# One table with x, K and V, own rows gathered whole, and 24 of 114 value slots weighed by ScalarE

**Trace summary.** The page is one execution under the profiler, slowest core; times in us unless marked ns, Lnnn a source line. Parts: engine busy times, 40 slices in busy tenths (PEclk is TensorE's granted clock), DMA queues, the critical chain, the costliest instruction groups (busy, mean ns, idle before and its releaser), DMA issues. The chain is left out here.

```text
span 515.5 us, 5410 instructions
## 1 busy us (share of the span) xinstructions
PE 403.9 (78%) x1568; PEld 233.0 (45%) x1582; DVE 317.4 (62%) x801; ACT 164.6 (32%) x481; POOL 237.3 (46%) x226
## 2 busy tenths in 40 slices
PE   5989999969989998787699229488697792299970
PEld 2334443323334443364457117366475571177660
DVE  1116043251521436777998999698986974999930
ACT  2222222211223320033235103435355361223680
POOL 2000000000056025775068778788787777787320
PEclk9989999988989999799799759979899898679996
DMA  9999999999999999999996503897678784767010
GB/s 294 402 413 403 404 413 410 350 364 409 407 409 355 370 394 412 404 407 407 405 348 216 176 7 96 268 308 229 215 239 273 238 301 168 240 187 251 27 40 14
DMA packets 55119, 150.46 MB, mean 292 GB/s; under 512 B 14942, under 2 KB 20062, under 8 KB 55088
## 3 DMA queue, kind: packets, MB, share of 16 engines
q1 hardware_dynamic: 25376, 69.35, 35.2%
q0 software_dynamic: 20640, 59.90, 34.3%
q10 hardware_dynamic: 9072, 20.84, 10.4%
HBM read 137.64 MB, written 21.25 MB: 308 GB/s over the span
## 5 line engine op out<-in xcount | busy, mean ns | idle before, releaser
L469 POOL DMA_INDIRECT arena<-kv_table,near x114 | 126.2, 1107 | 61.2 <-issue 33.2
L545 PE MATMUL bank<-w,xT 128*128 128x512 f32 x256 | 118.5, 607 | 1.5 <-DMA w<-in_L_gnn_Wks_dram 1.5
L598 PE MATMUL bank<-ident,arena 128*128 128x128 f32 x456 | 65.6, 303 | 59.3 <-DVE arena L1042 59.1
L433 POOL DMA_INDIRECT order_table<-rec,rank x32 | 33.0, 1031 | 150.2 <-DVE rank L948 140.8
L598 PEld LDWEIGHTS bank<-ident,arena 128*128 128x128 f32 x456 | 59.2, 158 | 66.8 <-issue 62.4
L996 DVE TENSOR_TENSOR row<-arena,bank 128x1024 f32<-128x1024 f32 (+5 forms) x34 | 65.8, 1936 | 20.3 <-DMA arena<-kv_table,near 14.7
L521 PE MATMUL bank<-arena,digit 128*128 128x512 bf16 x242 | 65.6, 410 | 12.0 <-DVE arena L861 11.3
L861 DVE TENSOR_TENSOR arena<-arena,ident 128x128 f32<-128x128 f32 x32 | 9.3, 290 | 105.2 <-DMA arena<-in_adj_dram 105.2
L583 PE MATMUL bank<-w,xT 128*128 128x512 f32 x128 | 67.2, 651 | 5.5 <-DVE lg L1027 4.5
L545 PEld LDWEIGHTS bank<-w,xT 128*128 128x128 f32 x256 | 47.9, 197 | 50.3 <-issue 49.8
L1042 DVE TENSOR_TENSOR arena<-arena,pr 128x1536 f32<-128x1536 f32 (+2 forms) x48 | 67.0, 1424 | 1.1
(11 more groups left out here) (87 smaller groups left out, 338.7 us busy)
## 6 DMA issues: line engine op xcount, KB each, us to landing
arena<-in_adj_dram SPq DMA_DIRECT2D x128, 512.0 KB, 18.9
kv_table<-row ACTq DMA_DIRECT2D x32, 512.0 KB, 7.5
row_x<-in_x_dram ACTq DMA_DIRECT2D x31, 128.0 KB, 7.0
arena<-kv_table,near POOLq DMA_INDIRECT x114, 5.5
w<-in_L_gnn_Wks_dram SPq DMA_DIRECT2D x2, 256.0 KB, 4.1
w<-in_L_gnn_Wvs_dram SPq DMA_DIRECT2D x2, 256.0 KB, 5.0
w<-in_L_gnn_Wqs_dram SPq DMA_DIRECT2D x2, 256.0 KB, 17.7
wo_sb<-in_L_gnn_Wo_dram SPq DMA_DIRECT2D x1, 512.0 KB, 7.4
```

The costliest lines, as they stand in the source:

```text
L433: nc.gpsimd.indirect_dma_start(order[:, :], bass.IndirectOffsetOnAxis(ap=rank[:, i:i + 1], axis=0), rec[:, i, :], None).then_inc(order_out ...
L469: nc.gpsimd.indirect_dma_start(gathered(t)[:, a, :], None, kv[:, :], bass.IndirectOffsetOnAxis(ap=near[:, place, 1 + a:2 + a], axis=0), bo ...
L545: last = nc.tensor.matmul(banks[KV + 2 * (n % 2) + j][:], xT[:, n % 2, c, :], w[:, c, j * HK:(j + 1) * HK], start=(c == 0), stop=(c == DC ...
L598: last = nc.tensor.matmul(banks[OT_PS[t % 2]][:, k * P:(k + 1) * P], v[:, a, HK + k * P:HK + (k + 1) * P], ident[:], start=(a == 0 and k = ...
```

**Starting point.**

| what | value |
|---|---|
| time, median of 3 runs | 516.01 us (515.53 to 519.65) |
| the profiled execution's own time | 517.27 us |
| its span | 515.5 us |
| TensorE matmul busy | 403.9 us (78%) |
| VectorE busy | 317.4 us (62%) |
| ScalarE busy | 164.6 us (32%) |
| GpSimd busy | 237.3 us (46%) |
| DMA, 0 to 264 us | busy share 1.02, 390 GB/s |
| VectorE, TensorE, ScalarE busy, 0 to 264 us | 117.4, 231.5, 65.9 us |

**Reference program.**

```python
adj = jnp.maximum(adjacency_matrix, jnp.eye(n))
keys = jnp.einsum('nj,hjk->hnk', node_matrix, Wks)
queries = jnp.einsum('nj,hjk->hnk', node_matrix, Wqs)
values = jnp.einsum('nj,hjk->hnk', node_matrix, Wvs)
atts = jnp.einsum('hqk,hmk->hqm', queries, keys) / key_dim ** 0.5
atts = atts - 1e+16 * (1.0 - adj)[None, :, :]
atts = jax.nn.softmax(atts, axis=-1)
y = jnp.einsum('hqm,hmk,hko->qo', atts, values, Wo)
out = _layernorm(x + y, axis=-1)
```

**Patch.** The K and V table becomes one table of x, K and V, 1280 numbers in a row. Eight transfers copy x into it. The own node is taken out of the neighbour list (the diagonal is multiplied by zero instead of set to one) and is always slot 0; from tile 4 on its x, K and V come with one gather of the whole row. The other slots gather K and V alone, through a view of the table in pieces of 256 numbers. The rooms for gathered rows are laid out anew in one space. In tiles with 3 or more slots ScalarE weighs the last one to three slots head by head (24 of 114). TensorE asks for the query one step later, from a copy of x transposed that is kept, and adds x to the result from that copy.

```diff
+    WIDE = 2 * HK + D
+    SHARE = [c // 4 if c > 3 else c // 3 for c in CAP]
-    kv = nc.dram_tensor("kv_table", (N, 2 * HK), fp32, kind="Internal").ap()
+    kvx = nc.dram_tensor("kvx_table", (N, WIDE), fp32, kind="Internal").ap()
...
+        pieces = kvx.rearrange("n (a d) -> (n a) d", d=D)
...
+            for c in range(X_COPIES):
+                pool.wait_ge(xT_ps, 3 * c + 1)
+                part = slice(c * N // X_COPIES, (c + 1) * N // X_COPIES)
+                nc.gpsimd.dma_start(x_rows[part, :], x[part, :]).then_inc(x_copied, 16)
             write_order(0)
             read_order(0)
...
+            pool.wait_ge(x_copied, 16 * X_COPIES)
+            for b in range(4):
+                pool.wait_ge(rows_out[b], 16 * (T // 4))
+
+            def fetch_self(t):
+
+                own_kv = bass.IndirectOffsetOnAxis(ap=rec[:, ORDER[t], 0:1], axis=0)
+                own = bass.IndirectOffsetOnAxis(ap=near[:, ORDER[t], 0:1], axis=0)
...
+                if t < X_FIRST:
+                    nc.gpsimd.indirect_dma_start(gathered(t)[:, 0, :], None, pieces, own_kv).then_inc(self_in[t % RING], 16)
+                else:
+                    nc.gpsimd.indirect_dma_start(with_x(t), None, kvx[:, :], own).then_inc(self_in[t % RING], 16)
+
+            def fetch_others(t):
+
+                for a in range(1, CAP[t]):
+                    nc.gpsimd.indirect_dma_start(gathered(t)[:, a, :], None, pieces,
+                                                 bass.IndirectOffsetOnAxis(ap=rec[:, ORDER[t], a:a + 1], axis=0),
+                                                 bounds_check=N * WIDE // D - 1, oob_is_err=False).then_inc(kv_in[t % RING], 16)
...
+            fetch_self(0)
             for t in range(T + LAG):
+                if t + 1 < T and t + 1 != GT:
+                    fetch_self(t + 1)
                 if t < T:
-                    fetch(t)
-                while asked <= ahead(t):
-                    fetch_x(asked)
-                    asked += 1
+                    fetch_others(t)
+                if t + 1 == GT:
+                    fetch_self(GT)
...
                 for a in range(CAP[t]):
-                    if a % WEIGHED == 0:
+                    if a >= CAP[t] - SHARE[t]:
+                        pe.wait_ge(weighted_act, sum(SHARE[:t]) + a - (CAP[t] - SHARE[t]) + 1)
+                    elif a % WEIGHED == 0:
...
-                nc.tensor.matmul(banks[Y_PS][:, 0:D], ident[:], xq(t), start=True, stop=False)
+                for c in range(DC):
+                    nc.tensor.matmul(banks[Y_PS][:, c * P:(c + 1) * P], xT[:, t % SIDES, c, :], ident[:],
+                                     start=(c == 0), stop=False, is_transpose=True)
...
             for v in range(T + 1):
                 if v == SORT_AT:
                     places(1)
+                if v + 1 < T:
+                    query(v + 1)
                 if v:
                     accumulate(v - 1)
                 if late_tile(v) is not None:
                     pack(late_tile(v))
-                if v + 2 < T:
-                    query(v + 2)
-                if v + 3 < T:
-                    turned(v + 3)
                 if v:
                     project_sum(v - 1)
+                if v + 2 < T:
+                    turned(v + 2)
...
+            def weigh(t):
+
+                v = gathered(t)
+                act.wait_ge(probs, t + 1)
+                for a in range(CAP[t] - SHARE[t], CAP[t]):
+                    for h in range(H):
+                        part = v[:, a, HK + h * KD:HK + (h + 1) * KD]
+                        last = nc.scalar.activation(part, part, ACT.Copy, scale=pr[:, t % SIDES, a, h:h + 1])
+                    last.then_inc(weighted_act, 1)
...
                 if v < T:
                     weights(v)
+                if 1 <= v <= T:
+                    weigh(v - 1)
...
-                nc.vector.tensor_tensor(d, d, ident[:], ALU.max).then_inc(diag_ok, 1)
+                nc.vector.tensor_tensor(d, d, others[:], ALU.mult).then_inc(diag_ok, 1)
...
-                for a in range(0, c, WEIGHED):
-                    b = min(a + WEIGHED, c)
+                for a in range(0, c - SHARE[t], WEIGHED):
+                    b = min(a + WEIGHED, c - SHARE[t])
                     p = pr[:, t % SIDES, a:b, :].unsqueeze(3).to_broadcast([P, b - a, H, KD])
                     nc.vector.tensor_tensor(val4[:, a:b], val4[:, a:b], p, ALU.mult).then_inc(weighted, 1)
```

More of the change, by code:

```diff
@@ L52, in graph_attention_resnorm_kernel, with scanned_from @@
     BUFFERS = 8
+    BUFFER = [t % BUFFERS if t < FIRST_LATE else BUFFERS - 2 + t % 2 for t in range(T)]
     PARTS = 4
-    BUFFER = [t % BUFFERS if t < FIRST_LATE else t % 2 for t in range(T)]
     USES = [BUFFER[:t + 1].count(BUFFER[t]) for t in range(T)]
     LAST_USE = [max([e for e in range(t) if BUFFER[e] == BUFFER[t]], default=-1) for t in range(T)]
-    SLOTS = 25
-    MORE = 8
+    PIECE = 6
+    UNITS = 159
+    POOL = UNITS * D
+    SLOT_UNITS = 2 * HK // D
+    FIRST_UNIT = PIECE * HK // D
+    ADJ_0 = POOL - BUFFERS * N
+    EARLY_UNITS = UNITS - 2 * N // D
     MORE_FROM = 12
-    PER = N // (2 * HK)
+    X_FIRST = 4
+    X_COPIES = 8
     def rooms():
-        user = [-1] * (SLOTS + MORE)
+        user = [-1] * UNITS
         plan = []
         for t, c in enumerate(CAP):
[L69 to L72, removed]
+            size = 1 + c * SLOT_UNITS
+            n = UNITS if t >= MORE_FROM else EARLY_UNITS
+            a = min(range(FIRST_UNIT, n - size + 1), key=lambda a: (max(user[a:a + size]), a))
+            plan.append((a, max(user[a:a + size]) + 1))
+            user[a:a + size] = [t] * size
         return plan
     ROOM = rooms()
[L77 to L83, removed]
+    assert all(ROOM[t][1] <= max(t - 2, 0) for t in range(T))
+    def scanned_from(a, b):
+        return max([t for t in range(T) if a * D < ADJ_0 + (BUFFER[t] + 1) * N and b * D > ADJ_0 + BUFFER[t] * N], default=-1) + 1
+    SCANNED = [scanned_from(ROOM[t][0], ROOM[t][0] + 1 + CAP[t] * SLOT_UNITS) for t in range(T)]
     WEIGHED = 3
+    SHARE = [c // 4 if c > 3 else c // 3 for c in CAP]
     BATCH = 4
@@ L93, in graph_attention_resnorm_kernel @@
     RESULTS = 5
-    X_AHEAD = 2
     LAG = 7
@@ L99, in graph_attention_resnorm_kernel @@
     LISTS_AT = 12
-    HALF = N // 2
-    kv = nc.dram_tensor("kv_table", (N, 2 * HK), fp32, kind="Internal").ap()
+    kvx = nc.dram_tensor("kvx_table", (N, WIDE), fp32, kind="Internal").ap()
     order = nc.dram_tensor("order_table", (N, 1 + NEAR), i32, kind="Internal").ap()
@@ L115, in graph_attention_resnorm_kernel @@
         ident = sb("ident", [P, P])
+        others = sb("others", [P, P])
         digit = sb("digit", [P, DIGITS, P], bf16)
@@ L124, in graph_attention_resnorm_kernel @@
         nodes = sb("nodes", [P, T], i32)
-        w = sb("w", [P, DC, 3 * HK])
+        w = sb("w", [P, DC, HK])
         wo_sb = sb("wo_sb", [P, HC, D])
         eps = sb("eps", [P, 1])
[L129 to L132, removed]
+        space = sb("space", [P, POOL])
+        xT = sb("xT", [P, SIDES, DC, P])
         keys = sb("keys", [P, BATCH, SEGS * 8], i32)
@@ L151, in graph_attention_resnorm_kernel @@
         near = sb("near", [P, T, 1 + NEAR], i32)
-        mask = sb("mask", [P, T, NEAR])
+        mask = sb("mask", [P, T, 1 + NEAR])
         crowd = sb("crowd", [P, 2 * len(BATCHES)])
@@ L156, in graph_attention_resnorm_kernel @@
         flag = sb("flag", [P, 1], i32)
-        spent = row[:].rearrange("p b c -> p (b c)")
-        prod = spent[:, 0:PIECE * HK].rearrange("p (a c) -> p a c", c=HK)
-        later_x = spent[:, (SIDES - 1) * 2 * HK:].rearrange("p (u d) -> p u d", d=D)
+        prod = space[:, 0:PIECE * HK].rearrange("p (a c) -> p a c", c=HK)
+        row = space[:, 0:SIDES * 2 * HK].rearrange("p (b c) -> p b c", c=2 * HK)
+        row_x = space[:, SIDES * 2 * HK:SIDES * WIDE].rearrange("p (b d) -> p b d", d=D)
+        w_kv = space[:, SIDES * WIDE:SIDES * WIDE + DC * 2 * HK].rearrange("p (c k) -> p c k", c=DC)
+        assert SIDES * WIDE + DC * 2 * HK <= ADJ_0
         lg = sb("lg", [P, SIDES, CAPS[0], H])
@@ L174, in graph_attention_resnorm_kernel @@
         shift = sb("shift", [P, SIDES, 1])
[L176 to L179, removed]
+        logits = space[:, POOL - 2 * N:POOL - N]
+        kT = space[0:KD, POOL - N:POOL]
+        spare = space[:, 0:POOL - 2 * N]
         taken = [0]
@@ L214, in graph_attention_resnorm_kernel @@
         wk_in = sem("wk_in")
+        x_copied = sem("x_copied")
+        x_first = [sem(f"x_first{i}") for i in range(X_FIRST)]
         wv_in = sem("wv_in")
@@ L227, in graph_attention_resnorm_kernel @@
         ident_ok = sem("ident_ok")
+        others_ok = sem("others_ok")
         before_zero = sem("before_zero")
@@ L249, in graph_attention_resnorm_kernel @@
         weighted = sem("weighted")
+        weighted_act = sem("weighted_act")
         oT_copied = sem("oT_copied")
@@ L278, in graph_attention_resnorm_kernel @@
```

(104 more changed lines are left out.)

**Effect.** The edit cost 5.5% of the run time.

The changed kernel takes 544.68 us (541.84 to 549.07), against 516.01 us before: a ratio of 1.0547 (95% interval 1.0460 to 1.0634). It is slower by about 28 us.

A forecast was written before the change was run, and what follows sets the result against it. GpSimd was taken to set the pace on gathered rows, with VectorE limiting once it is relieved. 28 us won less 12 given back (5 copies, 7 order) makes 16 us: 500 us, range 483 to 515.

The forecast's parts named there:

- the gain of 28 us: In the stage on gathered rows: 14 us less VectorE work plus most of its 14.7 us waiting for gathers, near 28 us.
- The new order and ScalarE's late slots give back 7 us: Projection and transpose come between a weighing and the next query, and ScalarE's slots last in each accumulation: 7 us lost.
- VectorE limits, and does 14 us less work: In the stage on gathered rows VectorE becomes the limit; 24 of 114 slots leave it, at 0.59 us each: 14 us.
- ScalarE's 192 small activations take 42 us, for which it has idle time: ScalarE's share of the weighing: 192 activations at the 217 ns of its small exponential, 42 us, fitting its idle time.
- With GpSimd relieved, most of the 14.7 us of waiting for gathers goes: Dropping 28 of 32 x gathers takes 38 us off GpSimd, so VectorE loses most of its 14.7 us of waiting.
- The copies of x move 4.2 MB, about 10 us, of which 5 us count: Ahead of the adjacency loads, copying x while DMA is full takes about 10 us at 400 GB/s; 5 us counted.
- The way in which I said it could turn slower: Copies delay the first stage 10 us; late queries stall VectorE about 1.2 us in each of 32: about 526 us.

**Why the prediction was wrong.**

The forecast was 500 us, faster; measured were 544.68 us. The main cause of the slowdown is TensorE's new order together with ScalarE's weighing. With both this order undone (TensorE again asks for a query ahead of the projection) and a move of the buffers of the late adjacency tiles undone, the kernel took 520.0 us (ratio 1.0058), with the buffers alone undone 539.67 us (1.0422): the order is worth 1.0422 - 1.0058 = 0.0364 of 516 us, or 18.8 us (the two intervals make that uncertain by some 3 us). The late adjacency buffers account for 1.0547 - 1.0422 = 0.0125, or 6.5 us (uncertain by some 5 us), and 3.0 us remain: what the rest of the change costs net. These three add up to the measured 28 us because each is the step from one kernel to the next. The shares depend on what else is undone: with the order alone undone the kernel took 530.43 us (1.0234), which makes the order 16 us.

That accounts for the slowdown, but not for the whole miss of 44.7 us. The forecast was 516 - 28 + 5 + 7: 28 us won in the stage that works on gathered rows, 5 lost to the copies of x and 7 to the new order with ScalarE's late slots. With order and buffers undone only the first two terms are left, which makes 493 us, and the kernel took 520.0 us. From VectorE's first to its last score (the product of a query with gathered K) the kernel before takes 281.0 us and that one 272.4 us: 8.6 us were won, not 28. Its first score starts 8.8 us later, not 5, and the stretch behind the last score takes 2.2 us more. So two steps of the prediction failed: the gain of 28 us, worth 8.6, and the 7 us for the order, which were 18.8. The buffers were not in it at all. The order in that run is not quite that of before: nearly every query of TensorE waits there for ScalarE's copy of its own x, 24.4 us in all instead of 1.0, and what that costs was not measured.

**"The new order and ScalarE's late slots give back 7 us."** This is the step that made the kernel slower. The mechanism was named, but its 7 us stood without a working. It is a loop: TensorE does its work in the order of its program, so transposing the next x waits behind the projection, this behind ScalarE's copy of the sum, this behind ScalarE's own slots, and these behind the layer norm that ScalarE begins only after it has copied the transposed x. A turn with one of ScalarE's slots in it takes 8.3 us in the trace, and a turn without one 6.3 us. The last four steps from tile to tile, of 1 to 3 slots, took 21.2 us / 4 = 5.3 us on average before and 33.0 us / 4 = 8.2 us after. The score's wait for queries rose from 1.4 to 29.6 us. Undoing either end opens most of it: the four steps take 25.7 us with VectorE weighing all slots and 22.6 us with the query asked early. The order is not free without ScalarE's slots: with VectorE weighing all of them the ratio is 1.0324, and 1.0114 with order and buffers undone as well, a difference of 11 us where the buffers made 6.5 us. The order without the slots and without the buffers was not run.

**"VectorE limits, and does 14 us less work."** This is half of the gain of 28 us that did not come. It is true in busy time: VectorE's weighing went from 67.0 to 53.6 us. It was worth little in time. With order and buffers undone, ScalarE's weighing made 520.0 us of 522.82 us, a difference that the intervals don't part. Of 13 us of work taken from VectorE, half came back as its waits: in that pair the score waited 20.1 us in all for gathers and queries instead of 13.4 us.

**"ScalarE's 192 small activations take 42 us, for which it has idle time."** The cost came out near, in part by luck: 47.7 us busy. The 217 ns were those of an exponential of other sizes. One of these activations takes 333 ns, but in a row they overlap, and eight take 2.00 us. The Trainium skill (ScalarE: Activation LUTs, "What ACT_TABLE_LOAD costs") gives 186 ns plus 0.833 ns a column, 93 ns more for each operand read through a per-partition pointer, here the scale, and an overlap of 93 ns back to back. For 64 columns that makes an estimate of 332 ns each and 239 ns from one to the next, and the trace agrees with 333 ns and (2.00 us - 0.333 us) / 7 = 238 ns. The idle time was there as a sum, but not at the moment when the slot was due: TensorE waited 17.5 us in 17 waits for just these slots (total, times, longest):

```profile
PE bank L615 <- ACT space L785: 17.5, 17, 1.4
```

**"With GpSimd relieved, most of the 14.7 us of waiting for gathers goes."** GpSimd was relieved (237.3 to 205.5 us busy), yet the score still waits 9.8 us for gathers, and 14.3 us with order and buffers undone. This is the other half of the gain that did not come. In the kernel before, GpSimd issued with gaps of no more than 0.4 us from 375 to 460 us, where these waits lie: there the rate set them. In the changed kernel it first waits for room itself. Its timeline around tile 25, the heavy one of 12 slots:

```profile
406.82 1.02 POOL L496 DMA_INDIRECT out_dram<-joined_sb,near  x1 [2.69 <-ACT joined_sb L821]
424.69 2.27 POOL L484 DMA_INDIRECT space<-kvx_table,near  x1 [16.84 <-PE bank L615]
427.26 1.01 POOL L489 DMA_INDIRECT space<-kvx_table,rec  x1 [0.30 <-issue]
...
448.44 0.99 POOL L489 DMA_INDIRECT space<-kvx_table,rec  x1 [0.30 <-issue]
```

It sits idle for 16.84 us until an accumulation (L615) frees the room for the own row of tile 25. Its program has this gather ahead of the four other slots of tile 24, whose own row was gathered at 401.87 us into a room already free, so these are held up with it. GpSimd then needs until 449 us for the gathers of the two tiles, for which VectorE waits 4.34 and 4.77 us. Fewer instructions don't help while an engine waits for room.

**"The copies of x move 4.2 MB, about 10 us, of which 5 us count."** The 10 us were right (adjacency tile 20 at 175.6 us instead of 165.5 us, and at 166.7 us with the copies undone), counting half was not: the gathers of K and V began 6.9 us later than before, and the first score came 8.4 us sooner once the copies were gone. On the whole the copies and the 28 gathers that they replace came out even: with x gathered from the input again the kernel took 548.56 us, a ratio of 1.0561 beside 1.0547.

**What the forecast didn't see: the buffers.** A line of the layout moved the late adjacency tiles from the buffers of tiles 16 and 17 to those of tiles 22 and 23. Tile 24 could then be loaded only after tile 22 was packed, and VectorE waited 6.75 us for it right ahead of its first score; with the old buffers the wait was 0.57 us.

The way in which I said it could turn slower, copies plus late queries, for 526 us, named two of the right causes. Its sum does not follow from its own terms: 1.2 us in each of 32 tiles are 38 us, and 516 - 28 + 10 + 38 makes 536 us. The stalls were not larger than that: 14 waits for the query, 29.6 us in all. What it had wrong was the 28 us that were to stand against them.

**What to carry to other kernels.**

When work moves to an idle engine or an engine's program is reordered, follow one whole turn of the steady state through all the in-order engines and add up the links; if the turn is longer than the bottleneck's own work on a light tile, that turn is the new pace, whatever the busy shares say. Ask of every wait for data whether it is for rate or for room before crediting it to a faster producer. And read the layout lines of a diff as schedule: which earlier user must be done before a buffer can be loaded again.

**What the runs showed of the hardware.**

A gather of 128 rows cost GpSimd nearly the same for rows of 1, 4 and 5 KB: the median was 966 ns for rows of 1 KB (x), 997 ns for 4 KB (K and V) and 967 ns for 5 KB (the whole own row). So a gather saved relieved GpSimd by about 1.3 us with the gap of 0.3 us, and widening one cost it nothing here.

A copy of 4.2 MB within DRAM, made while the DMA engines were full, held the other loads up by 8.9 us at tile 20 (175.6 us, and 166.7 us with the copies alone left out). At the 400 GB/s that the engines moved, 4.2 MB are 10.5 us counted once and 21 us counted for reading and writing, so it counted about once.
